# Attention loop of a two-layer block: the second key projection moves to the output product's bank, and the box distances are made in two batches instead of one

**Profiler page.** How to read it: one execution, slowest core, us unless ns; L and a number is a source line. 1 busy time by engine, 2 the same in 40 slices (tenths; PEclk the granted TensorE clock), 3 DMA queues, 4 the chain that set the end, 5 groups by cost and what they waited for, 6 DMA issues and landing times. The chain is left out here.

```text
span 618.4 us, 15285 instructions
## 1 busy us (share of the span) xinstructions
PE 465.6 (75%) x5707; PEld 353.5 (57%) x5717; DVE 452.3 (73%) x1020; ACT 380.5 (62%) x705; POOL 217.3 (35%) x202
## 2 busy tenths in 40 slices
PE   6276799999999999999998255250899606599996
PEld 6265677777777787777886223240455403366664
DVE  7975877778687877878777598682344587878886
ACT  4674587788877778877855258232666614555553
POOL 2630623242323423332332221725466552810000
PEclk9668899999999999999999855655555555789998
DMA  9106000000000000000000320024000000000000
GB/s 231 48 1 149 2 3 3 2 1 0 0 0 0 2 2 1 0 0 0 0 2 1 60 44 1 2 45 72 2 1 3 2 0 1 0 2 19 18 17 17
DMA packets 19405, 11.64 MB, mean 19 GB/s; under 512 B 10040, under 2 KB 17296, under 8 KB 19360
## 3 DMA queue, kind: packets, MB, share of 16 engines
q1 hardware_dynamic: 18784, 10.86, 8.1%
q0 software_dynamic: 512, 0.18, 0.1%
q10 hardware_dynamic: 64, 0.00, 0.0%
HBM read 6.64 MB, written 1.05 MB: 12 GB/s over the span
## 5 line engine op out<-in xcount | busy, mean ns | idle before, releaser
L822 POOL TENSOR_TENSOR gprob<-gprob 128x512 f16<-128x512 f32 x64 | 74.8, 1169 | 147.2 <-ACT gprob L1036 146.8
L1036 ACT CAST gprob<-gprob 128x512 f16<-128x512 f32 x64 | 39.7, 621 | 27.3 <-DVE gprob L1131 27.3
L1124 DVE TENSOR_REDUCE negmax<-psM 128x4 bf16<-128x512 f32 x64 | 43.6, 682 | 17.1 <-PE psM L879 17.1
L1131 DVE SCALAR_TENSOR_TENSOR gprob<-psG,prob 128x512 f32<-128x512 f32 x64 | 44.0, 687 | 14.7 <-ACT prob L1070 7.2
L901 PEld LDWEIGHTS psG<-kron,emb 128*128 128x128 f16 x768 | 48.8, 99 | 9.3
L901 PE MATMUL psG<-kron,emb 128*128 128x128 f16 x768 | 53.9, 220 | 0.0
L1913 DVE SCALAR_TENSOR_TENSOR cmat<-psMS,decay 128x512 f32<-128x512 f32 x32 | 20.6, 686 | 40.4 <-ACT decay L1883 27.9
L1816 POOL TENSOR_TENSOR cmat<-cmat 128x512 f16<-128x512 f32 x32 | 36.3, 1156 | 26.1 <-ACT cmat L1888 26.1
L1070 ACT ACTIVATE prob<-psS 128x512 f32<-128x512 f32 x64 | 34.6, 592 | 14.2 <-PE psS L893 14.1
L923 PE MATMUL aux<-woT,attT 128*128 128x128 f32 x256 | 32.8, 281 | 12.3 <-ACT qT L1018 11.5
L1018 ACT ACTIVATE qT<-aux,biasT 128x128 f32<-128x128 f32 x128 | 36.5, 371 | 4.9 <-PE aux L857 4.9
(11 more groups left out here) (361 smaller groups left out, 1244.3 us busy)
## 6 DMA issues: line engine op xcount, KB each, us to landing
kS<-ctxT SPq DMA_DIRECT2D x24, 64.0 KB, 2.3
qS<-qT SPq DMA_DIRECT2D x24, 64.0 KB, 2.3
out_dram<-x_sb SPq DMA_DIRECT2D x4, 256.0 KB, 2.3
raw<-in_L_xattn_Wq_dram SPq DMA_DIRECT2D x1, 512.0 KB, 9.3
raw<-in_L_xattn_Wk_dram SPq DMA_DIRECT2D x1, 512.0 KB, 7.4
raw<-in_L_xattn_Wv_dram SPq DMA_DIRECT2D x1, 512.0 KB, 7.6
raw<-in_L_xattn_Wo_dram SPq DMA_DIRECT2D x1, 512.0 KB, 7.2
w<-in_L_ffn_w_dram SPq DMA_DIRECT2D x2, 256.0 KB, 2.9
```

Source lines behind the costliest of these rows:

```text
L822: nc.gpsimd.tensor_tensor(gprob2[:, u % 2, 1], gprob[:, u % 2], gprob2[:, u % 2, 0], ALU.subtract).then_inc(gplo_ready, 1)
L1036: nc.scalar.copy(gprob2[:, u % 2, 0], gprob[:, u % 2]).then_inc(gphi_ready, 1)
L1124: v.tensor_reduce(negmax[:, u % 2], psM[u % 2][:], AX.X, ALU.max, negate=True).then_inc(negmax_ready, 1)
L1131: v.scalar_tensor_tensor(out=flat(gprob[:, u % 2]), in0=flat(psG[:]), scalar=1e-6 * G_UP, in1=flat(prob[:, u % 2]), op0=ALU.max, op1=ALU.m ...
```

**Starting point.**

| | us |
|---|---|
| median of 3 runs (620.75 to 622.3) | 620.87 |
| the profiled execution | 620.2 |
| its span | 618.4 |
| scores of slot 2, slot 3, slot 4 and slot 5 start at | 93.31, 111.42, 128.84, 146.93 |
| TensorE busy, of the span | 465.6 (75%) |
| VectorE busy | 452.3 (73%) |
| ScalarE busy | 380.5 (62%) |
| GpSimd busy | 217.3 (35%) |

**Reference program.**

```python
x = x + _L0_xattn_ref(_layernorm(x, axis=-1), ctx_1024, ctx_1024, fside_BxSx4_0, ...)

def _L0_xattn_ref(queries, keys, values, boxes, Wq, bq, Wk, bk, Wv, bv, Wo, bo, Wg, bg):
    ...
    delta_x = jnp.log(jnp.clip(jnp.abs((cx - jnp.swapaxes(cx, 1, 2)) / w), 0.001, None))
    ...
    emb = box_relational_embedding(boxes)      # sin and cos of 100 * [dx, dy, dw, dh]
    g = jax.nn.relu(jnp.einsum('bnmd,hd->bhnm', emb, Wg) + bg[None, :, None, None])
    q = (queries @ Wq.T + bq).reshape(b, nq, H, D_K).transpose(0, 2, 1, 3)   # H = 16, D_K = 64
    k = (keys @ Wk.T + bk).reshape(b, nk, H, D_K).transpose(0, 2, 1, 3)
    v = (values @ Wv.T + bv).reshape(b, nk, H, D_V).transpose(0, 2, 1, 3)
    a = jnp.einsum('bhqd,bhkd->bhqk', q, k) / jnp.sqrt(jnp.float32(D_K))
    mn = jax.nn.softmax(jnp.log(jnp.clip(g, 1e-06, None)) + a, axis=-1)
    out = jnp.einsum('bhqk,bhkd->bqhd', mn, v).reshape(b, nq, H * D_V)
    return out @ Wo.T + bo
```

**Change tried.** Two edits of the loop, and one that the second needs.

The second projections of the next batch change places and banks: the keys come first, into `aux[0]`, the queries second, into `aux[1]`. `out_proj` waits for `k_ready` in place of `q_ready`. VectorE's second `k_out` moves ahead, from behind the clips to between `weigh(b, 3)` and the second `neg_max`. ScalarE's `q_out` stays where it was and reads the other bank.

The distances of the even batch (`distance(b + 3, 0)`, seen from an odd slot) are made at the end of the odd slot, behind `residual`; an even slot makes only those of the odd batch. Slot 0 still makes both. The loop's last odd slot makes the distances of a batch 16 that doesn't exist, so three `memset` set the spare places of `beta`, `alpha` and `gamma` in the preparation.

```diff
@@ gpsimd, preparation @@
+            for spare in (beta, alpha, gamma):
+                order.add(g.memset(spare[:, B], 0.0))
             order.add(g.memset(vx2[:, :, 0, :, DK:], 1.0))
@@ tensor, slots @@
                 if not last:
-                    q_proj(b + 1, 1, 0)
+                    k_proj(b + 1, 1, 0)
                     after(pe, attT_ready, 2 * b)
-                    k_proj(b + 1, 1, 1)
+                    q_proj(b + 1, 1, 1)
                 if not first:
                     if not last:
-                        pe.wait_ge(q_ready, 2 * (b + 1) + 2)
+                        pe.wait_ge(k_ready, 2 * (b + 1) + 2)
                     pe.wait_ge(attT_ready, 2 * b)
                     out_proj(0)
@@ scalar, slots @@
-                    q_out(b + 1, 1 - par, 1, 0)
+                    q_out(b + 1, 1 - par, 1, 1)
@@ vector, slots @@
                 if par == 0 and made(b + 2):
-                    distance(b + 2, 0)
+                    if known(b, 0):
+                        distance(b + 2, 0)
                     distance(b + 3, 1)
...
                 weigh(b, 3)
                 if not last:
+                    k_out(b + 1, 1 - par, 1, 0)
                     neg_max(b + 1, 1)
                 if par == 0 and made(b + 2):
                     clip(b + 2, 0)
                     clip(b + 3, 1)
-                if not last:
-                    k_out(b + 1, 1 - par, 1, 1)
                 normalise(b, par, 1)
                 if not first:
                     residual(b - 1)
+                if par == 1 and made(b + 3):
+                    distance(b + 3, 0)
```

**After the run.** The kernel now needs 0.65% less time.

The changed kernel takes a median of **616.14 us** (614.23 to 617.01, 7 runs) against 620.47 us (619.04 to 622.3, 7 runs) for the kernel before. The ratio is 0.9935, with a 95% interval of 0.9909 to 0.996: some 4.0 us faster by the ratio, 4.3 by the two medians. The forecast was 617.8 us, with a range of 615.8 to 620.4. The profiled execution took 617.01 us, span 615.2 (before 620.2 and 618.4); the forecast for it was 617.15.

The account below looks back on a forecast made before the run. TensorE was busiest, with gaps to win, racing ScalarE's and GpSimd's chain from tail to middle. Gains 6.6 + 0.7 less losses 3.5 and 0.75 gave 3.05 us: 620.87 to 617.8 us, range 615.8 to 620.4.

Parts of the forecast that it names:

- The output product comes earlier: In the tails, TensorE's output product starts after the key copy, 0.70 us earlier, leaving a gap of 0.13 us.
- The query copy comes later: In the odd tail, ScalarE's query copy reads the second projection and starts 0.41 us later.
- Odd tail, a loss of 0.5 us: Odd tail to even middle: geometry 0 and the next middle come 0.5 us late, bounds 0.41 and 0.84, seven times.
- low half done at 129.98 + 1.26: Odd tail: GpSimd's low half of the embedding starts 0.41 us later and takes 1.26 in place of 1.15 us.
- the first rival: Odd tail: GpSimd is held up by all four distances, costing 0.84 us each time; 620.2 us in total, chance 0.14.
- Even tail, a gain of 1.1 us: Even middle to odd middle: the next middle comes 1.1 us earlier, bounds 0.9 and 1.24, six times.
- Slot 0, a loss of 0.75 us: Slot 0: the query copy moves 0.78 us later and delays slot 1's `weigh(b, 0)`, losing 0.75 us once.
- Slot 14, a gain of 0.7 us: Slot 14, without distances or logarithms: the output product's 0.70 us pass on through slot 15's geometry 1, gaining 0.7 us.
- Nothing behind the loop changes but its start: After the loop: later work only starts at another time, with no gain or loss of its own.
- ScalarE's chain the bound in even tails: Even tails, start of odd slots: only 0.13 of 1.1 us arrives; 623.6 us in total, slower, chance 0.06.
- The output product not earlier: Tails: banks change hands but the output product starts no earlier; even tails give about 0.45 us; 622.4 us, chance 0.04.
- The query copy without a price: Odd tails: the later query copy costs nothing, through unseen slack; 614.3 us in total, chance 0.06.

Follow-up runs that it names:

- experiment 3: Changed kernel with the odd tail's four distances ahead of the residual instead of behind it: 615.54 us, ratio 0.9931.
- experiment 2: Kernel before with only the distances moved and the three memsets added; banks, waits and key copies as before: 616.37 us, ratio 0.9957.
- experiment 5: Changed kernel with every second query copy, in all tails, on VectorE instead of ScalarE: 605.06 us, ratio 0.975.
- experiment 1: Changed kernel without the moved distances and memsets, so only banks and projection order differ from the kernel before: 618.77 us, ratio 0.9981.
- experiment 4: Changed kernel with the second query copy on VectorE instead of ScalarE in odd tails only: 607.49 us, ratio 0.9801.
- experiment 6: Changed kernel with ScalarE's sines table load ahead of the late query copy in odd tails, instead of behind it: 610.8 us, ratio 0.9843.

**Why the prediction was right, point by point.**

**The output product comes earlier, 0.70 us: right.** Its gap is 0.12 us (0.13 forecast), and nobody holds it.

**The query copy comes later, 0.41 us: right.** Counted from the end of the first of the second projections, which was 125.37 before and is 124.19 + 0.83 = 125.02 now, `low_emb` starts 4.62 us on in place of 4.20, geometry 0 5.92 in place of 5.50, and the middle 10.58 in place of 10.16. All three are 0.42 us later: the delay goes down the chain without a loss or a gain.

**Odd tail, a loss of 0.5 us: right in kind, mis-sized.** Measured 0.23 to 0.39, 0.33 on average. The term "low half done at 129.98 + 1.26" took the earlier trace rows for its size, where GpSimd's operation beside a distance had lasted 1.26 us. Here it lasted 1.16 beside four of them, and 1.15 alone, because it started 0.19 us behind a distance and not 0.09 as in the earlier trace rows (experiment 3). The other part is that the second projections now start 6.50 us behind the odd middle in place of 6.57, which takes 0.07 from the 0.42; what moved them I did not trace. The wait that I allowed for its start (the upper bound, and the first rival) did not come either: `low_emb` starts 129.64 - (128.84 + 0.62) = 0.18 us behind `high_emb`, and 0.17 in experiment 2, where no distance had begun. In these tails what was paid was all VectorE's.

The Trainium skill (SBUF — State Buffer, section "SBUF: two separate sides") has the two engines share their ports as an exclusive lock. The trace agrees for VectorE: the distance that meets the 1.16 us row is held to its end. For GpSimd the forecast derived a wait of at most the rest of one distance, some 0.3 us. The most that these profiles show is 0.1 us (1.24 to 1.26 against 1.15), and `low_emb` started inside a distance and lost nothing, where such a lock would have had it wait: here the measurement decides.

**Even tail, a gain of 1.1 us: right, slightly low.** Measured 1.15 to 1.21, 1.19 on average. In the pair of slots shown, geometry 3 comes 0.61 us earlier, counted from the middle, in place of 0.54; the query copy 0.21 in place of 0.13; `weigh(b, 0)` 0.97 in place of 0.92. The rest is the value halves, 1.28 in place of 1.52 us: I had written that only the second "can win a little more", and this little is 0.24 us. Because of it 1.21 us pass on, where `weigh` alone would give 0.97.

**These two terms make the difference.** Forecast 6 x 1.1 - 7 x 0.5 = 3.1 us for slots 1 to 14, measured 4.84: 0.5 us of the difference come from the even tails (7.14 in place of 6.6) and 1.2 from the odd ones (2.31 in place of 3.5). The even gain lies within the forecast's bounds of 0.9 and 1.24, the odd loss under its lower bound of 0.41. A pair takes 34.65 us, where 34.9 was forecast.

**Slot 0, a loss of 0.75 us: right.** 0.8 us between profiles whose clock fell at the same place, and by the path that was forecast: the copy 0.77 later, `weigh(b, 0)` 0.78. That the first pair of profiles shows it is luck, since their clocks happened to fall alike; the repeats differ by more.

**Slot 14, a gain of 0.7 us: right.** The stretch behind its middle gained 0.33 in the first pair only because the turn of the attention just ahead of the last output product took 1.50 us in place of 1.09, partly at the lower clock. Where the clock fell later, the gain is 0.7 (table above).

**"Nothing behind the loop changes but its start": wrong in this pair**, by the 1.73 us of the last output product. It cancelled most of what the gain was undersized by, so it is luck that 617.15 and 617.01 agree so well. The terms as measured, 4.84 - 0.8 + 0.7, make 4.7 us of gain in place of 3.05. The ratio of the runs gives 4.0 us, with 2.5 to 5.6 as its interval, which holds both. Of the 1.7 us between the forecast of 617.8 and the measured 616.14, 0.4 is the kernel before, which had 620.87 then and 620.47 in these runs.

**The rivals.** GpSimd held by all the distances: out by experiment 3. ScalarE's chain the bound in even tails: out by 1.21 us measured; in experiment 5 that chain had only 0.11 us to give. The output product not earlier: out. The query copy without a price: out, experiment 1 shows its 0.36 us. Its condition was right in one way that I had not weighed: the copy need not stand in that chain at all, and taking it out of the odd tails gave more than the change itself, 7.8 us over slots 1 to 14 in experiment 4 against 4.84.

**What to carry to other kernels.**

When two evacuations change places, the one that becomes later is priced by what is queued behind it on its engine, and not by its reader. Here 0.6 of the 0.7 us on TensorE was kept in the even tails, and all of it and 0.35 us more was handed back in the odd ones, until the late copy went to an engine that stood idle at that moment: then the whole change gave 12.6 to 13.3 us over slots 1 to 14 in place of 4.8. No run takes the copy off ScalarE with the queries left first, so how much of the 12.6 needs the exchange isn't shown. Cost such an edit from one synchronising point to the next, once for each kind of tail. When whole executions differ among themselves by more than the edit, compare profiles by those stretches, and only where the granted clock ran alike in both.

**What the runs showed of the hardware that I had not expected.**

- Who pays when VectorE's distances (each starting 0.26 us behind the one before) and a GpSimd operation of 1.15 us meet depends on less than a tenth of a microsecond. GpSimd starting 0.04 to 0.08 us behind a distance's start lost nothing, and that very distance was held to GpSimd's end, although it had started first; 0.09 to 0.12 us behind, GpSimd took 0.1 us more and the next distance was held; 0.19 us or more behind, GpSimd lost nothing again. The first case in experiment 6:

```profile
128.62 1.27 DVE L1172 TENSOR_SCALAR arg<-beta,alpha,gamma 128x128 f32 x1
...
128.66 1.16 POOL L818 TENSOR_TENSOR emb<-wave,emb 128x512 f16<-128x512 f32 x1 [2.47 <-ACT emb L1064]
```

- A distance that is held does not cost its hold and its own time. In experiment 2 four of them took 1.60 us, of which the first lasted to the end of `low_emb`.
- The places where the granted clock falls differ between executions of one kernel. At the end of the loop 16 matmuls of 128x128 in fp32 took 2.05 us in one and 3.79 in the other of two executions of the kernel before: 1.7 us on the path, over a third of what this change is worth. In slot 0 the kernel before took 1.3 us longer where the clock fell at another place (20.61 against 19.32), and the changed kernel 1.4 us less where it didn't fall (18.70 against 20.10).
- The same evacuation with a bias, 128x512 from PSUM, took ScalarE 1.14 us in four activations and VectorE 0.68 in one addition with the bias spread out.
